# Late slot table of a routed feed-forward from half-precision one-hots, one token tile per expert tile

**Profile.** How to read it: one execution, slowest core, us unless ns; L and a number is a source line. 1 busy time by engine, 2 the same in 40 slices (tenths; PEclk the granted TensorE clock), 3 DMA queues, 4 the chain that set the end, 5 groups by cost and what they waited for, 6 DMA issues and landing times.

```text
span 692.5 us, 22288 instructions
## 1 busy us (share of the span) xinstructions
PE 604.8 (87%) x8063; PEld 445.7 (64%) x8063; DVE 516.3 (75%) x1105; ACT 398.3 (58%) x846; POOL 291.1 (42%) x245
## 2 busy tenths in 40 slices
PE   2589889999999999989897887899999999999940
PEld 1357656666667766757564555777888888878820
DVE  5886898898775978767777997677766667666735
ACT  4334677857567477567868776355444444444414
POOL 4777583633454733443102011143444444444322
PEclk9879999999999999999999899799999999999995
DMA  8534343060331212313426016212333222233226
GB/s 275 163 102 121 111 136 126 14 172 2 85 103 55 66 36 77 98 59 86 137 87 198 2 32 210 73 32 36 52 53 50 48 48 47 48 48 53 42 46 219
DMA packets 39860, 59.75 MB, mean 86 GB/s; under 512 B 6768, under 2 KB 27504, under 8 KB 39632
## 3 DMA queue, kind: packets, MB, share of 16 engines
q1 hardware_dynamic: 32272, 48.12, 23.0%
q0 software_dynamic: 7488, 10.23, 9.1%
HBM read 34.08 MB, written 11.67 MB: 66 GB/s over the span
## 4 chain that ended last, share of the span: by engine, by line
PE 44%; DVE 9%; ACT 4%; issue 2%; DMA 2%; SPq 1%; ACTq 0%; POOL 0%; DVEq 0%
PE bank L1682 9%; PE bank L1684 5%; DVE mxc L1082 3%; PE scores L1672 3%; PE scores L1674 3%; PE scores L1673 3%; PE bank L1672 2%; PE bank L1674 2%; PE bank L1286 2%; PE bank L1673 2%; PE bank L1312 2%; ACT probs L742 2%; PE scores L1337 1%; PE scores L1409 1%; DMA w_sb<-acc_rows 1%
## 5 line engine op out<-in xcount | busy, mean ns | idle before, releaser
L742 ACT ACTIVATE probs<-scores 128x768 f32<-128x768 f32 (+1 forms) x128 | 114.5, 918 | 53.8 <-PE scores L1343 42.5
L627 POOL DMA_INDIRECT acc_rows<-x,slot_row x39 | 62.7, 1609 | 118.1 <-DVE x L1195 118.1
L1682 PE MATMUL bank<-w_sb,wp 128*128 x312 | 109.7, 379 | 1.8 <-DVE wp L1182 1.8
L1082 DVE TENSOR_REDUCE mxc<-scores 128x4 f32<-128x1024 f32 x64 | 76.5, 1218 | 20.3 <-PE scores L1357 20.0
L1684 PE MATMUL bank<-w_sb,wp 128*128 x312 | 85.1, 273 | 0.0
L813 ACT ACTIVATE probs<-scores,b_sb 128x128 f32<-128x128 f32 x160 | 45.6, 369 | 59.8 <-PE scores L1674 59.8
L813 ACT ACTIVATE probs<-bank,b_sb 128x128 f32<-128x128 f32 x152 | 43.6, 370 | 57.1 <-PE bank L1674 57.0
L1180 DVE CAST wp<-probs 128x512 f16<-128x512 f32 x78 | 34.7, 445 | 55.5 <-ACT probs L813 55.3
L1047 DVE TENSOR_REDUCE mx<-scores 128x6 f32<-128x768 f32 x64 | 60.0, 951 | 15.5 <-PE scores L1325 15.1
L1672 PE MATMUL scores<-xT,w_sb 128*128 128x128 f16 x320 | 60.9, 223 | 2.2 <-DVE xT L906 1.2
L589 POOL TENSOR_TENSOR w_sb<-w_sb 128x512 f16<-128x512 f32 x32 | 37.4, 1177 | 58.1 <-ACT w_sb L715 57.9
(11 more groups left out here) (264 smaller groups left out, 1717.7 us busy)
## 6 DMA issues: line engine op xcount, KB each, us to landing
w_sb<-w_sb SPq DMA_DIRECT2D x192, 64.0 KB, 2.3
wstage<-in_w_exp SPq DMA_DIRECT2D x16, 512.0 KB
w_sb<-in_w_exp SPq DMA_DIRECT2D x8, 512.0 KB, 5.1
wp<-in_w_exp SPq DMA_DIRECT2D x8, 512.0 KB, 3.9
x_sb<-in_x_by_feature SPq DMA_DIRECT2D x8, 256.0 KB, 3.4
ctx_raw<-in_ctx SPq DMA_DIRECT2D x8, 256.0 KB, 3.3
x_res<-in_x SPq DMA_DIRECT2D x8, 256.0 KB, 3.1
x_rows<-x SPq DMA_DIRECT2D x8, 256.0 KB, 3.1
```

The source lines that it names most:

```text
L627: nc.gpsimd.indirect_dma_start(out=acc_rows[:, :], out_offset=bass.IndirectOffsetOnAxis(ap=slot_row[:, n:n + 1], axis=0), in_=yb[n % 2], i ...
L742: nc.scalar.activation(probs[:, 2 * (k % 4):2 * (k % 4) + 2, 0:cols], ps_p[pair[u, k, b]][:, :, 0:cols], ACT.Exp, scale=(SELF_SCALE, CROSS ...
L1082: nc.vector.tensor_reduce(mxc[:, 2 * k:2 * k + 2, :], ps_p[pair[u, k, b]][:, :, :].rearrange("p h (a k) -> p h a k", a=2), axis=AX.X, op=A ...
L1682: mm(o[:, 0:2 * D], ah[:, u, f, :], weights(e, at, 2 * D), start=(f == 0), stop=(f == FC - 1), skip_group_check=True)
```

**Timings so far.**

- time, median of 3: 696.76 us (696.32 to 698.15)
- profiled execution, own time: 694.99 us
- its span in the profile: 692.5 us
- mean granted TensorE clock: 0.961
- TensorE matmul busy: 604.8 us (87%)
- VectorE busy: 516.3 us (75%)
- ScalarE busy: 398.3 us (58%)
- GpSimd busy: 291.1 us (42%)
- chain that ended last: PE 44%, DVE 9%, ACT 4%, issue 2%, DMA 2%

**Computes.**

```python
gate_probs = softmax(x @ Wg + bg)                       # 8 experts
topk_probs, topk_idx = top_k(gate_probs, 2)
topk_probs = topk_probs / topk_probs.sum(-1, keepdims=True)
weights = einsum("bske,bsk->bse", one_hot(topk_idx, 8), topk_probs)
h = gelu(einsum("bsd,edf->bsef", x, W1) + b1)
y = einsum("bsef,efd->bsed", h, W2) + b2
return einsum("bsed,bse->bsd", y, weights)
```

**Patch.** For the late group: one-hots are written in half precision; the names of the lane one-hot and the row one-hot are exchanged, with the same values on the same side of the product; the gate weight is multiplied by 2^14 and split into a half-precision part and a remainder, which gives three value columns (token, weight high, weight low) and two matmuls in place of one for each choice. The table is multiplied by 2^-14 when it is read. One token tile is handled for each expert tile: one-hots after tiles 0 to 5 (VectorE), values after 1 to 6 (ScalarE), matmuls after 2 to 7 (TensorE). Before, it was two token tiles after each of three expert tiles. The list of late tiles is computed in three parts (5, 6 and 5 of the same 16 operations), after tiles 2, 4 and 6, and the table is completed two tiles later.

```diff
+G_SCALE = 2.0 ** 14
+LATE_T = NT - SEEN * TT
+        late16 = swaps[:, :].bitcast(F16).rearrange("p (s n) -> p s n", s=4)
+        late_row, late_lane = [late16[:, 0:2, i * 2 * P:(i + 1) * 2 * P].rearrange("p s (c l) -> p s c l", c=2) for i in range(2)]
+        late_vals = late16[:, 2:4, 0:6 * P].rearrange("p s (c a l) -> p s c a l", c=2, a=3)
+        weight_high = sb("weight_high", [P, 2, NT - SEEN * TT], F16)
+        weight_low = sb("weight_low", [P, 2, NT - SEEN * TT])
 # ScalarE
+            def late_values(t):
+                act_e.wait_ge(v_oh, t + 1)
+                s, late = t % 2, t - GATE[1][1]
+                nc.scalar.activation(late_vals[:, s, :, 0, :], late_lane[:, s, :, :], ACT.Identity,
+                                     scale=tab[:, C_TOK1 + t:C_TOK1 + t + 1])
+                for c in range(2):
+                    for a, weight in ((1, rs1[:, 4 + c, t:t + 1]), (2, weight_low[:, c, late:late + 1])):
+                        last = nc.scalar.activation(late_vals[:, s, c, a, :], late_lane[:, s, c, :], ACT.Identity, scale=weight)
+                last.then_inc(a_oh, 1)
             for n in range(FIRST):
                 tile(n, n % 2, 2 * (n - 1) if n >= 2 else None, n > 0)
-                if n in (2, 3, 4):
-                    gate_values(GATE[1][1] + 2 * (n - 2))
-                    gate_values(GATE[1][1] + 2 * (n - 2) + 1)
+                if 0 <= n - 1 < LATE_T:
+                    late_values(GATE[1][1] + n - 1)
 # VectorE, gate_choose
-                link(nc.vector.tensor_tensor(rs1[:, 4:6, at], rs1[:, 2:4, at], rs1[:, 6:7, at].broadcast_to([P, 2, t1 - t0]), ALU.mult))
+                link(nc.vector.scalar_tensor_tensor(rs1[:, 4:6, at], rs1[:, 2:4, at], G_SCALE,
+                                                    rs1[:, 6:7, at].broadcast_to([P, 2, t1 - t0]), ALU.mult, ALU.mult))
+                if g:
+                    link(nc.vector.tensor_copy(weight_high[:, :, :], rs1[:, 4:6, at]))
+                    link(nc.vector.tensor_tensor(weight_low[:, :, :], rs1[:, 4:6, at], weight_high[:, :, :], ALU.subtract))
 # VectorE
+            def late_onehots(t):
+                dve.wait_ge(pe_slot, 2 * (t - 1))
+                lanes = tab[:, C_LANE:C_LANE + P].unsqueeze(1).broadcast_to([P, 2, P])
+                for o, i in ((late_row, 2), (late_lane, 0)):
+                    last = nc.vector.tensor_tensor(o[:, t % 2, :, :], lanes,
+                                                   rs1[:, i:i + 2, t].unsqueeze(2).broadcast_to([P, 2, P]), ALU.is_equal)
+                last.then_inc(v_oh, 1)
                 if n == 0:
                     gate_slots(*GATE[1])
-                elif n in (1, 2, 3):
-                    gate_onehots(GATE[1][1] + 2 * (n - 1))
-                    gate_onehots(GATE[1][1] + 2 * (n - 1) + 1)
-                elif n == 4:
-                    gate_late_tiles()
-                elif n == 5:
+                    late_onehots(GATE[1][1])
+                elif n < LATE_T:
+                    late_onehots(GATE[1][1] + n)
+                elif n == LATE_T + 1:
                     dve.wait_ge(pe_slot, 2 * NT)
                     nc.vector.tensor_tensor(slots_all, ps_slots[1], slots_kept, ALU.add).then_inc(v_S, 1)
-                elif n == 6:
+                elif n == LATE_T + 2:
                     gate_late_rows()
+                if n in (2, 4, 6):
+                    gate_late_tiles(n // 2 - 1)
 # TensorE
+            def late_scatter(t):
+                pe.wait_ge(a_oh, t + 1)
+                s = t % 2
+                for c in range(2):
+                    rows, values = late_row[:, s, c, :], late_vals[:, s, c, :, :].rearrange("p a l -> p (a l)")
+                    mm(ps_slots[1], rows, values[:, 0:2 * P], start=(t == GATE[1][1] and c == 0), stop=False, skip_group_check=True)
+                    mm(ps_slots[1][:, P:2 * P], rows, values[:, 2 * P:3 * P], start=False, stop=(t == NT - 1 and c == 1),
+                       skip_group_check=True).then_inc(pe_slot, 1)
-                elif n in (2, 3, 4):
-                    for t in range(GATE[1][1] + 2 * (n - 2), GATE[1][1] + 2 * (n - 1)):
-                        gate_scatter(1, t, GATE[1][1], NT - 1)
-                elif n == 6:
+                elif 0 <= n - 2 < LATE_T:
+                    late_scatter(GATE[1][1] + n - 2)
+                elif n == LATE_T + 2:
                     gate_table(1, slots_all, FIRST, N_TILES)
```

More of the change, by code:

```diff
@@ L1148, in _, with gate_late_tiles @@
                     dve.wait_ge(pe_fin, 1)
-                    nc.vector.tensor_copy(slot_w[:, 0:FIRST], ps_fin[0][:, FIRST:2 * FIRST])
+                    nc.vector.tensor_scalar(slot_w[:, 0:FIRST], ps_fin[0][:, FIRST:2 * FIRST], 1.0 / G_SCALE, None, ALU.mult)
                     nc.vector.tensor_scalar(slot_row[:, 0:FIRST], ps_fin[0][:, 0:FIRST], -1.0, None, ALU.add).then_inc(v_rows, 1)
-            def gate_late_tiles():
-                dve.wait_ge(pe_w[1], B)
+            def gate_late_tiles(part):
@@ L1154, in gate_late_tiles @@
                 count, tiles, start, early = ex[0], ex[1], ex[2], ex[3]
[L1155 to L1164, removed]
+                if part == 0:
+                    dve.wait_ge(pe_w[1], B)
+                    count_tiles(count, tiles, ltmp)
+                    link(nc.vector.tensor_tensor(tiles[:, :], tiles[:, :], early[:, :], ALU.subtract))
+                    tiles_before(start, tiles, ltmp)
+                elif part == 1:
+                    link(nc.vector.tensor_tensor(pick[:, 0:E], start[:, :], tab[:, C_EP:C_EP + E], ALU.mult))
+                    link(nc.vector.tensor_reduce(own[:, 0:1], pick[:, 0:E], axis=AX.X, op=ALU.add))
+                    link(nc.vector.tensor_tensor(own[:, 2:3], own[:, 0:1], own[:, 1:2], ALU.subtract))
+                    link(nc.vector.tensor_tensor(own[:, 2:3], own[:, 2:3], tab[:, C_RP:C_RP + 1], ALU.add))
+                    link(nc.vector.tensor_tensor(own[:, 4:5], tab[:, C_RP:C_RP + 1], own[:, 1:2], ALU.is_lt))
+                    link(nc.vector.scalar_tensor_tensor(own[:, 3:4], own[:, 4:5], -1000.0, own[:, 2:3], ALU.mult, ALU.add))
+                else:
+                    tile_choice(FIRST, N_TILES, start, tiles, flat)
@@ L1169, in gate_late_rows @@
                 link(nc.vector.tensor_copy(slot_t[0][:, at], ps_fin[1][:, 0:n]))
-                link(nc.vector.tensor_copy(slot_w[:, at], ps_fin[1][:, n:2 * n]))
+                link(nc.vector.tensor_scalar(slot_w[:, at], ps_fin[1][:, n:2 * n], 1.0 / G_SCALE, None, ALU.mult))
                 link(nc.vector.tensor_scalar(slot_t[1][:, at], slot_t[0][:, at], 0.0, tab[:, C_DUMMY:C_DUMMY + 1],
```

**Estimate beforehand.** The prediction took TensorE to bound the kernel in the expert stage. Its terms, -8.2 + 2.0 + 0.7 = -5.5 us, with 0.3 us allowed for small stalls, gave 691.5 us, range 689.0 to 694.6.

**Effect.** Run time went down by 0.95%.

The changed kernel took 690.17 us (689.03 to 691.28, four runs) against 696.54 us for the kernel before, timed beside it: ratio 0.9905, 95% interval 0.9881 to 0.993, that is 6.4 us faster (4.9 to 8.3). Timed again later, beside new runs of the kernel before (691.09 us against 695.61 us), the ratio was 0.9935 (0.9909 to 0.996), 4.5 us faster. The profiled execution took 689.03 us, its span is 687.2 us (before: 692.5).

A forecast was written before the change was run, and what follows sets the result against it.

The forecast's parts named there:

- scatter and waits together: Expert stage, three tiles with the late scatter: 24.97 us against 16.7 for ordinary ones, so 8.2 us on the critical path.
- 6.0 us of idle time: TensorE in the late-scatter tiles: idle time put down to ScalarE's one-hot values, a wait the change removes.
- The new half-precision matmuls: Late scatter on TensorE: twelve pairs of 256 and 128 columns remain, 0.17 us a pair, 2.0 us in all.
- The first pair of one-hots: VectorE, ahead of the split that releases TensorE at 448.0 us: this start comes 0.7 us later.
- Small stalls: An allowance of 0.3 us on top of the sum of -5.5 us.
- The late gather of tile 11: Late tiles' table and rows come two tiles later; the gather should still land in time, with a small margin.
- The way to a slower kernel: Fuller VectorE in first tiles and tile 11's late gather each stall TensorE: 7 us together, 698.5 us; chance of slower 0.03.

**Why the prediction was right.**

The forecast was 691.5 us, 5.3 us faster; 690.17 us was measured (6.4 us faster), and 691.09 us the second time (4.5 us faster).

**The main cause.** In the first expert tiles TensorE is what sets the pace, and the building of the late slot table stood in its way for 8.3 us. The change took the stretch from the start of expert tile 2 to the transposes in tile 10 from 55.53 to 49.63 us. Two parts make it up, and they are not independent. The new schedule alone (one token tile for each expert tile, made by VectorE, ScalarE and TensorE in three successive tiles, with full-precision matmuls) took it to 52.10 us: the waits for ScalarE's values went. The half-precision format brought the other 2.5 us: it took the matmuls of one token tile from 0.87 to 0.33 us, 3.2 us for six of them, and 0.7 us of that was lost again, because with the shorter tiles VectorE twice released the next one only just in time. With the format alone, in the old schedule, the stretch grew to 62.21 us and the kernel was slower (ratio 1.007, interval 1.004 to 1.0101): ScalarE's values took longer (1.68 us for a token tile instead of 0.98), TensorE waited for them twice in each of three places, and after each the granted clock fell to 0.50 for some 3 us.

**Step by step.**
- The prediction put scatter and waits together at 8.2 us, and that was right: 2.78 us in each of three places.
- How it splits was read wrongly, without harm to the sum. The prediction put 6.0 us of idle time down to ScalarE. That figure adds the waits of weight loads (3.9 us) to those of matmuls (2.0 us), which are largely the same time. A full-precision matmul takes 0.43 us where nothing holds it up (measured with the schedule alone), so in each place the four of them took 1.7 us and the other 1.1 us of the 2.78 were waits: 5.1 and 3.2 us in all. The 3.4 us that the schedule alone gave agree with the second.
- The new half-precision matmuls were put at 2.0 us, and 0.33 us for each of six token tiles is 2.0.
- The first pair of one-hots ahead of the operation that releases tile 2 was put at 0.7 us and cost 0.69 us: from an operation of VectorE's that stands a little ahead of both (L949, now L969) to the start of tile 2 it was 2.77 us before and 3.46 us after. With that pair moved behind the releasing operation it was 2.79 us.
- Small stalls were put at 0.3 us and measured 0.7: two tiles took 6.25 and 6.15 us instead of 5.84, because VectorE made a third of the list of late tiles on top of its one-hots. With the list moved out of them they took 5.84 and 5.83 us.
- The late gather of tile 11, which was to land with a small margin, did come in time: it was issued at 493.66 us, and TensorE waited for nothing from there to the transposes at 497.67 us that need it. A scatter that stood behind it waited 1.7 us; TensorE shows no wait behind it, from 498 to 640 us.
- The way to a slower kernel, a tile's worth of new waits, did not come about: the waits for VectorE in this part were 2.4 us, 0.7 us more than before.

The prediction's sum was -5.2 us with the stalls; measured in the trace were -5.9 + 0.7 = -5.2 us. What the whole kernel gained, 6.4 us once and 4.5 us the second time, scatters around that by what executions differ in elsewhere: the first transposes of the expert stage stood at 437.4 us in one execution of the changed kernel and at 440.7 us in another, and from the transposes in tile 10 to the end the two took 189.5 and 188.2 us.

**What to carry to other kernels.**

A cheaper operation behind a wait gives nothing, and can cost if it makes the producer's work longer, as the half-precision format did here: first place producer and consumer so that the consumer's turn comes a full round later, then make the operation cheap. Work that is added to an engine off the critical path belongs behind the operation that the critical engine waits for, and is better cut into pieces of one round each: the list in thirds cost TensorE 0.7 us, and the whole list in one place 2.2 us (one run). Read the cost of a matmul and of the wait ahead of it from the starts of its neighbours, not from sums of idle time that count weight loads and matmuls both.

**What the runs showed of the hardware.**

- With the number format changed and the old schedule kept, TensorE waited 1.25 us, ran four half-precision matmuls in 0.5 us and waited 1.06 us. Each time some 3 us at half the clock followed, beginning 0.4 to 1.2 us after the second wait, and cost 1.7 us: three times out of three. In each of the three places of the kernel before, a wait of 0.7 us ahead of 1.9 us of full-precision matmuls left the clock at 1.00.
- A full-precision matmul of 256 columns took 0.43 us, a half-precision one 0.11 us (454.21 to 454.32): four times as much.
- A wait can cost more than its idle time. From the start of tile 2, after the 1.9 us wait, to its transposes are 30 matmuls; they took 2.34 us (448.04 to 450.38 in the changed kernel's timeline), with the clock at 1.00. Thirty of the same shape took 1.78 us where nothing had been waited for just ahead of them (456.98 to 458.76 in the kernel before). The wait need not be long: after 1.2 us of it in the kernel before they took 2.35 us. The 6.25 us tile of the changed kernel showed no idle time at all, but such thin issue. The chain of the changed kernel, start us, us, what:

```profile
461.47 0.11 PE scores L1712
461.58 0.06 PE scores L1713
461.63 0.06 PE scores L1714
461.69 0.11 PE scores L1712
```

Three matmuls take 0.22 us here instead of 0.17. VectorE had released this tile at 460.05 us, only 0.5 us before its first matmul at 460.54; the tile before it was released 1.6 us ahead (452.91, first matmul at 454.54) and issued every 0.055 us. That TensorE had too little lead to run ahead is the likely reason; it was not tried by itself.
